# A dense plan by a running slot number, with every dense unit whole in one slot

## The chip, the cores and the metric

The kernel runs on one core of a Trainium2 chip. The metric is the device time of one launch in microseconds. Engines are named as in the profile: PE is TensorE's matmuls and PEld its weight loads, DVE is VectorE, ACT is ScalarE, POOL is GpSimd, SP is SyncE, which only issues transfers. ACTq is ACT's instruction queue.

## The reference

Two transformer-like blocks on x of 4 batches, 1024 tokens, 512 features:

```python
tp = silu(time_emb) @ Wt + bt                       # 6 vectors of 512 per batch
h = layernorm(x, g1, be1) * (1 + scale_msa) + shift_msa
q, k, v = heads(h @ Wqkv + bqkv)                    # 16 heads of 32
attn = softmax(q k^T / sqrt(32)); h = (attn v) @ Wproj + bproj
x = x + gate_msa * h                                # end of the attention stage
h = layernorm(x, g2, be2) * (1 + scale_mlp) + shift_mlp
x = x + gate_mlp * (gelu(h @ W1 + b1) @ W2 + b2)
# second block: masked two-way MLP and an MLP with tanh-gelu, each with its own layernorm and gate
```

Everything is float32 at the ends. Inside, each float32 operand is held as a high and a low 16-bit part, and a product is three matmuls (high by high, high by low, low by high).

## The kernel before

The program has two stages. `attention` writes x after the first residual to DRAM, and `feed_forward` does the three MLPs on it. The change touches `attention` alone.

Attention goes batch by batch (four windows, `window(b)` on each engine), in a window head by head (`h` of 16), and in a head by eight slots (`r` of 8). So there are 512 slots. In one slot PE does, in this order:

- a pair of score matmuls into `s_max` (L543), for the row maxima of the head after this one, three steps ahead,
- two score matmuls into `s_exp` (L560), which ACT turns into exponentials `p32` (L758),
- 16 small matmuls into `pv` (L581, L583) with the exponentials of three slots ago (`LAG = 3`), which need their low part `p_lo`. POOL makes seven of the eight low parts of a head (L852), DVE the eighth (L1002),
- in some slots a piece of "dense" work, which is all the rest: it belongs to the window but not to a head.

In slots 5 and 6 the `s_max` pair comes after `pv`, and in slot 5 a one-row matmul of the maxima (L550) stands before it. In slot 3 a dense piece comes first, ahead of `s_max`, and in all others last.

DVE takes in one slot: what empties a dense unit finished in the slot before (`split_bg` L957, L962, L967, or `gated_product` L991, or `use_late`), then the row maximum (`take_max`, L996), in slot 0 the low part of the eighth pair (`low_part`, L1002), in slots 2 and 6 the sum and the reciprocal of a finished half of `pv` (`take_pv`, L1011 and L1013). The `pv` matmuls of slots 3 and 7 wait for these, those of slot 2 for the low part. In heads 1 and 2 it also does the layernorm statistics of the next batch (L944). ACT first empties the finished dense unit (`empty_bg`, L686: the high part), then does the two exponentials; DVE's split waits for that high part. All engines run their lists in order.

Dense work of a window `b`, in units that each fill the one PSUM buffer `bg`:

- `o` (8 units): transposes of the last batch's attention output, four transposes each (L435),
- `p` (8): its projection, 13 matmuls (L460, L463); DVE multiplies by the gate and POOL adds the residual (L822),
- `x` (8): transposes of the next batch's normalised tokens,
- `qk` (16) and `v` (8): the next batch's q, k and v, 12 matmuls of 512 columns or 24 of 256 (L442, L452),
- in window 0, instead of `o` and `p`, 11 `a` units (float32 rows of the condition matrices, L470) and 3 `c` units (their transposes).

Window 3 has no next batch, so only `o` and `p`. Which unit stands in which slot is a table by hand (`later`, `late_places`, `p_places`, `STARTS`): the units `o` and `x` take one slot each, eight in a row in head 0 and in head 4, and every other unit is cut in two halves in neighbouring slots, from slots 0, 3 and 6 of a head. A unit can start only when `bg` was emptied of the one before.

SP stores the residual rows and loads new ones at places in the same table of heads (`window` of SP), and at the start of each head it loads the operands of the head three later.

Of the kernel before, what the change touches and what calls it, by code (L numbers as in the profile page):

```python
# [34 lines left out]
NB = 4  # L35
L = 1024
D = 512
H = 16
# [44 lines left out]
def attention(nc, ctx, t, dram):  # L83
# [66 lines left out]
    def work(i):  # L150
# [3 lines left out]
    later = {5: [("qk", 0, 0), ("qk", 4, 0), ("qk", 0, 1)], 6: [("qk", 4, 1), ("qk", 1, 0), ("qk", 5, 0)],  # L154
             7: [("qk", 1, 1)], 8: [("qk", 5, 1)],
             9: [("v", 0, 0), ("v", 0, 1)], 10: [("qk", 2, 0), ("qk", 6, 0), ("v", 0, 2)],
             11: [("qk", 2, 1), ("qk", 6, 1)], 12: [("v", 0, 3)],
             13: [("v", 1, 0), ("v", 1, 1), ("v", 1, 2)], 14: [("v", 1, 3), ("qk", 3, 0), ("qk", 7, 0)],
             15: [("qk", 3, 1), ("qk", 7, 1)]}
    late_places = {h: [("a", d) for d in range(3 * h, min(3 * h + 3, len(late_units)))] for h in range(4)}  # L160
    p_places = {1: [("p", 0), ("p", 1), ("p", 2)], 2: [("p", 3), ("p", 4), ("p", 5)], 3: [("p", 6), ("p", 7)]}
    STARTS = {1: (3,), 2: (3, 6), 3: (0, 3, 6)}

    dense, order, bg_at, sp_at = [], [], {}, {}
    for b in range(NB):
        places = {**(p_places if b else late_places), **(later if b + 1 < NB else {})}
        mine = {}
        for h in range(H):
            if (h == 0 and b) or (h == 4 and b + 1 < NB):
                for r in range(8):  # L170
                    mine[h, r] = (("o" if h == 0 else "x", r // 4, r % 4), 0, 1)
            elif h in places:
                for at, task in zip((0, 3) if h == H - 1 else STARTS[len(places[h])], places[h]):
                    for part in range(2):
                        mine[h, at + part] = (task, part, 2)
                    if task[0] == "a" and late_units[task[1]][1] % 3 == 1 and late_units[task[1]][0] == "ada":
                        mine[divmod(8 * h + at + 2, 8)] = (("c", late_units[task[1]][1] // 3), 0, 1)
            for r in range(8):
                if (h, r) in mine and mine[h, r][1] == 0:
                    task = mine[h, r][0]  # L180
                    bg_at[b, task] = len(order)
                    order.append((b, task))
                    if task[0] not in ("p", "a", "c"):
                        sp_at[b, task] = len(sp_at)
        dense.append(mine)
# [75 lines left out]
    def filled(b, h, r, slots=1):  # L261

        h, r = divmod(8 * h + r - slots, 8)
        task, part, parts = dense[b].get((h, r), (None, 0, 0))
        return task if part == parts - 1 else None
# [20 lines left out]
    with nc.Block() as block:  # L286

        @block.sync
        def _(sp):
# [59 lines left out]
            def window(b):  # L349
# [9 lines left out]
                for h in range(H):  # L359
# [11 lines left out]
                    if b == 0:  # L371
                        for _, d in late_places.get(h, ()):
                            after_late(d)
                        if h == 4:
                            sp.wait_ge(bias_out, 3 * 16)
                            sp.wait_ge(gates_out, 7 * 16)
                    else:
                        for n in {1: (0, 1, 2), 2: (3,)}.get(h, ()):
                            sp.wait_ge(x1_ready, (b - 1) * 8 + n + 1)
                            store_x1(b, n)  # L380
                            sp.wait_ge(x1_out[n], (b - 1) * 32 + 16)
                            load_x(b, n + 4)
                        if h == 3:
                            for n in range(4, 8):
                                sp.wait_ge(x1_ready, (b - 1) * 8 + n + 1)
                                store_x1(b, n)
                        if h == 4:
# [40 lines left out]
        def _(pe):  # L428
# [50 lines left out]
            def late_piece(d, part):  # L479
                kind, u = late_units[d]  # L480
                w = late_stage[d % 2]
                if part == 0:
                    pe.wait_ge(late_in[d % 2], 16 * (d // 2 + 1))
                halves = range(2 * part, 2 * part + 2)
                return batch_rows(bg[0:NB, :], w, bv4 if kind == "att" else sil, halves)

            def dense_piece(b, h, r):
                task, part, parts = dense[b][h, r]
                kind, n = task[0], bg_at[b, task]
                out = bg  # L490
                if part == 0 and n:
# [9 lines left out]
                if kind == "a":  # L501
                    mm = late_piece(task[1], part)
# [12 lines left out]
                elif kind == "p":  # L515
                    if task[1] % TG == 0 and part == 0:
                        pe.wait_ge(bg_lo, sp_at[b, ("o", task[1] // TG, 3)] + 1)
                    if task[1] == 0 and part == 0:
                        pe.wait_ge(gate_in, b * 32)
                    mm = projection(out[:], task[1], range(2 * part, 2 * part + 2))  # L520
                elif kind == "qk":
                    if part == 0 and task[1] == 0:
                        pe.wait_ge(bg_lo, sp_at[b, ("x", task[2], 3)] + 1)
                    mm = cols_product(out[:], task[1], task[2], range(2 * part, 2 * part + 2))
                else:

                    mm = rows_product(out[:, 256 * part:256 * part + 256], 2 * task[2] + part, U_QKV + 2,
                                      slice(256 * task[1], 256 * task[1] + 256), range(KC))
                if part == parts - 1:
                    mm.then_inc(bg_full, 1)  # L530
# [281 lines left out]
        def _(pool):  # L812
# [11 lines left out]
            def normalise(b, h, half):  # L824

                n = 2 * h + half
                if n == 0 and b:
                    pool.wait_ge(bg_full, bg_at[b, ("o", NT - 1, KC - 1)] + 1)
# [753 lines left out]
```

## Time and profile before

| what | us |
|---|---|
| median of 3 runs (2779.3 to 2779.66) | 2779.33 |
| the profiled execution | 2778.36 |
| its span | 2776.6 |
| window 0 of attention (131.5 to 456.2) | 324.7 |
| window 1 (to 762.2) | 306.0 |
| window 2 (to 1066.0) | 303.8 |
| window 3 (to 1320.4) | 254.4 |

The windows are taken from one instruction: the 1024 exponentials of L758 are two per slot and sixteen per head, so the start of every 16th marks a head and of every 256th a window. What comes before 131.5 us is the first batch's preparation, and what follows 1320.4 us the last projection and then the feed-forward stage.

### The profile page before, as it was taken

The numbers are of one execution on the slowest core, as the hardware profiler recorded it, in microseconds if no ns is written. First come the engines' busy times: TensorE is split into PE (matmuls) and PEld (weight loads), VectorE is DVE, ScalarE is ACT, GpSimd is POOL, SyncE is SP. The second block draws the span as 40 slices with busy tenths as digits, with TensorE's granted clock in tenths as the row PEclk, the third lists the DMA queues.
The fourth block names the chain that finished last, engine by engine and source line by source line (L and its number), as shares of the span: only waits on it lengthen the run. The fifth ranks groups of instructions, "written<-read, shape, count | busy, mean of one in ns | idle before, by whom it ended". The sixth has DMA issues, their size and how long they took to land.

```text
span 2776.6 us, 47073 instructions
## 1 busy us (share of the span) xinstructions
PE 2577.7 (93%) x19022; PEld 1312.1 (47%) x19228; DVE 1706.7 (61%) x2466; ACT 988.1 (36%) x1722; POOL 1182.5 (43%) x791
## 2 busy tenths in 40 slices
PE   8788998999988999988599999999999999999997
PEld 3334555555545555444244444444444444444443
DVE  4477777777777777786365565336553365533654
ACT  4235555555546555566242122111121111211221
POOL 1056886978787877999300211003110031100310
PEclk9899999999999999999799999999999999999999
DMA  3141102211130102210342000100010000100001
GB/s 139 54 143 35 28 21 81 64 24 24 37 101 26 24 24 61 79 25 13 114 167 91 8 8 31 39 0 8 8 37 33 1 8 8 54 16 1 8 8 68
DMA packets 47479, 119.45 MB, mean 43 GB/s; under 512 B 10031, under 2 KB 10183, under 8 KB 41854
## 3 DMA queue, kind: packets, MB, share of 16 engines
q1 hardware_dynamic: 46238, 116.26, 12.9%
q8 instruction: 156, 2.56, 0.4%
q14 instruction: 61, 0.50, 0.1%
q10 hardware_dynamic: 1024, 0.13, 0.0%
HBM read 72.04 MB, written 18.96 MB: 33 GB/s over the span
## 4 chain that ended last, share of the span: by engine, by line
PE 49%; DVE 1%; issue 0%; DMA 0%; POOL 0%; DVEq 0%; POOLq 0%
PE hid L1279 24%; PE acc L1294 24%; PE tp L1259 2%; DMA fx<-x_dram 0%; DVE fh_lo L1414 0%; DVE fh_hi L1412 0%; DVE fgated L1467 0%; DVE fstats L1435 0%; DVE wf_lo L1423 0%; DVE xn L1450 0%; POOL frstd L1380 0%; DVE fx L1470 0%; DVE fmv L1440 0%; DVE fvar_eps L1442 0%; DVEq L1468 0%
## 5 line engine op out<-in xcount | busy, mean ns | idle before, releaser
L852 POOL TENSOR_TENSOR p_lo<-p 128x1024 f16<-128x1024 f32 x448 | 866.5, 1951 | 329.0 <-ACT p L758 328.3
L758 ACT ACTIVATE p<-s_exp 128x512 f32<-128x512 f32 x1024 | 562.7, 596 | 478.0 <-PE s_exp L560 469.1
L996 DVE TENSOR_REDUCE neg_max<-s_max 128x1 bf16<-128x1024 f32 x512 | 621.6, 1220 | 155.4 <-PE s_max L543 144.5
L1329 ACT ACTIVATE fr<-hid,cols 128x512 f32<-128x512 f32 x256 | 176.0, 688 | 967.2 <-PE hid L1279 965.3
L1380 POOL TENSOR_TENSOR frstd<-fvar_eps,minus_half 128x4 f32<-128x4 f32 x25 | 25.6, 1023 | 1073.0 <-DVE fvar_eps L1442 1073.0
L1412 DVE CAST a_hi<-fr 128x512 f16<-128x512 f32 x256 | 123.3, 482 | 566.3 <-ACT fr L1329 566.2
L1279 PE MATMUL hid<-fh_hi,wf_hi 128*128 128x512 f16 x1024 | 389.1, 380 | 6.6 <-DVE fh_lo L1414 6.6
L1279 PE MATMUL hid<-fh_hi,wf_lo 128*128 128x512 f16 x1024 | 388.9, 380 | 4.0 <-issue 0.2
L1294 PE MATMUL acc<-wf_hi,a_lo 128*128 128x512 f16 x1024 | 388.1, 379 | 2.9
L1294 PE MATMUL acc<-wf_hi,a_hi 128*128 128x512 f16 x1024 | 388.1, 379 | 0.0
L1294 PE MATMUL acc<-wf_lo,a_hi 128*128 128x512 bf16 x968 | 366.9, 379 | 0.0
L1279 PE MATMUL hid<-fh_lo,wf_hi 128*128 128x512 bf16 x952 | 361.3, 380 | 0.0
L581 PE MATMUL pv<-v_all,p 128*128 128x65 f16 x4096 | 302.9, 192 | 54.9 <-DVE inv_l L1013 26.9
L543 PE MATMUL s_max<-k_st,q_st 96*128 96x512 f16 x1024 | 314.2, 392 | 21.5 <-DVE neg_max L996 13.2
L581 PEld LDWEIGHTS pv<-v_all,p 128*128 128x128 bf16 x4096 | 270.0, 98 | 132.7 <-POOL p_lo L852 57.9
L560 PE MATMUL s_exp<-q_st,k_st 97*128 97x512 f16 x1024 | 325.9, 390 | 3.8 <-DMA q_st<-mrow 1.9
L583 PE MATMUL pv<-v_all,p_lo 128*128 128x33 f16 x4096 | 294.0, 180 | 0.0
L583 PEld LDWEIGHTS pv<-v_all,p_lo 128*128 128x128 f16 x4096 | 253.7, 97 | 49.6 <-issue 3.6
L1414 DVE TENSOR_TENSOR a_lo<-fr,a_hi 128x512 bf16<-128x512 f32 x256 | 197.2, 770 | 8.8
L560 PEld LDWEIGHTS s_exp<-q_st,k_st 97*128 97x128 f16 x1024 | 100.3, 99 | 169.9 <-ACT p L758 68.4
L1279 PEld LDWEIGHTS hid<-fh_hi,wf_hi 128*128 128x128 f16 x1024 | 100.4, 98 | 125.3 <-issue 8.1
L1279 PEld LDWEIGHTS hid<-fh_hi,wf_lo 128*128 128x128 bf16 x1024 | 100.4, 98 | 121.5 <-issue 1.1
(192 smaller groups left out, 2993.5 us busy)
## 6 DMA issues: line engine op xcount, KB each, us to landing
fx<-x_dram SPq DMA_DIRECT2D x10, 1024.0 KB, 4.8
fgates<-in_w SPq DMA_DIRECT2D x10, 1024.0 KB, 4.8
xt<-in_x SPq DMA_DIRECT2D x8, 1024.0 KB, 9.1
q_st<-qk_hi SPq DMA_DIRECT2D x128, 64.0 KB, 2.0
k_st<-qk_hi SPq DMA_DIRECT2D x128, 64.0 KB, 2.0
xr<-in_x SPq DMA_DIRECT2D x32, 256.0 KB, 3.7
x_dram<-xr SPq DMA_DIRECT2D x32, 256.0 KB, 2.4
out<-fx SPq DMA_DIRECT2D x8, 1024.0 KB, 5.1
```

The lines of the kernel that those rows point to most:

```text
L543: mm = nc.tensor.matmul(s_max[(SM_USES * h + i) % 2][:, j, :], q[0:STACK, i * P:(i + 1) * P], k[0:STACK, j * TILE:(j + 1) * TILE], start=T ...
L560: nc.tensor.matmul(s_exp[i % 2][:], k_st[h % NST][0:STACK + 1, kc * P:(kc + 1) * P], q_st[h % NST][0:STACK + 1, half * TILE:(half + 1) * T ...
L581: nc.tensor.matmul(pv[:, g, 0:VW], hi[:, 2 * at + 1:2 * (at + P):2], v_all[:, h, kc, 0:VW], start=(r % 4 == 0 and c == 0 and g == 0), stop ...
L583: mm = nc.tensor.matmul(pv[:, g, HD:VW], p_lo[r % RING][:, c, g * P:(g + 1) * P], v_all[:, h, kc, HD:VW], start=False, stop=(r % 4 == 3 an ...
L758: nc.scalar.activation(p32[:, r % RING, i % 2, :], s_exp[i % 2][:], ACT.Exp, scale=SCALE).then_inc(exp_done, 1)
L852: nc.gpsimd.tensor_tensor(p_lo[r % RING][:].rearrange("p c n -> p (c n)"), flat, flat.bitcast(BF16)[:, 1::2], ALU.subtract).then_inc(lo_po ...
L996: nc.vector.tensor_reduce(neg_max[:, e, i:i + 1], s_max[(SM_USES * h + i) % 2][:], AX_XY, ALU.max, negate=True).then_inc(sm_free, 1)
L1279: mm = nc.tensor.matmul(hid[m % 2][:], w[:, un, kc, col:col + P], a[u][:, kc, :], start=(kc == 0 and k == 0), stop=(kc == KC - 1 and k == 2))
L1294: mm = nc.tensor.matmul(acc[g][:], a[m % 4][:, g * P:(g + 1) * P], w[:, un, kc, :], start=(m == 0 and k == 0), stop=(last and k == 2))
L1329: nc.scalar.activation(r32[n % 4][:], src, func, bias=bias, scale=scale).then_inc(r32_full, 1)
L1412: nc.vector.tensor_copy(hi, r32[n % 4][:]).then_inc(split_hi, 1)
L1414: nc.vector.tensor_tensor(lo, r32[n % 4][:], hi, ALU.subtract).then_inc(split_done, 1)
```

## The change

The table by hand is replaced by a list of units in order and a running slot number `at` over the 128 slots of a window. In windows 0 to 2 a unit of `o` or `x` takes one slot and leaves one free, so they stand in every second slot. Every other unit is done whole in one slot, with two slots without dense work behind it; near the end of a window the last gap is left out. `x` starts at slot 37 or later. In window 3 the `o` units stand five slots apart (those of all token tiles for one chunk of features before the next chunk), the `p` units nine. SP's stores, loads and waits, and the wait of POOL's `normalise`, follow the new places.

```diff
-    later = {5: [("qk", 0, 0), ("qk", 4, 0), ("qk", 0, 1)], 6: [("qk", 4, 1), ("qk", 1, 0), ("qk", 5, 0)],
...
-    late_places = {h: [("a", d) for d in range(3 * h, min(3 * h + 3, len(late_units)))] for h in range(4)}
-    p_places = {1: [("p", 0), ("p", 1), ("p", 2)], 2: [("p", 3), ("p", 4), ("p", 5)], 3: [("p", 6), ("p", 7)]}
-    STARTS = {1: (3,), 2: (3, 6), 3: (0, 3, 6)}
+    o_tasks = [("o", u, fc) for u in range(NT) for fc in range(KC)]
+    x_tasks = [("x", u, fc) for u in range(NT) for fc in range(KC)]
+    p_tasks = [("p", n) for n in range(GPB)]
+    a_tasks = [("a", d) for d in range(len(late_units))]
+    qkv_tasks = [("qk", c, u) for u in range(NT) for c in (0, KC)] + \
...
     for b in range(NB):
-        places = {**(p_places if b else late_places), **(later if b + 1 < NB else {})}
         mine = {}
+        if b + 1 < NB:
+            tasks = (o_tasks + p_tasks if b else a_tasks) + x_tasks + qkv_tasks
+        else:
+            tasks = sorted(o_tasks, key=lambda task: task[2]) + p_tasks
+        at = 0 if b + 1 < NB else 1
+        for task in tasks:
+            if task == x_tasks[0]:
+                at = max(at, 4 * 8 + 5)
+            width = 1 if task[0] in ("o", "x") else 2
+            mine[divmod(at, 8)] = task
+            ended[b, task] = at
+            if task[0] == "a" and late_units[task[1]][1] % 3 == 1 and late_units[task[1]][0] == "ada":
+                mine[divmod(at + 2, 8)] = ("c", late_units[task[1]][1] // 3)
+            if b + 1 < NB:
+                at += width + (1 if at + width + 1 < 8 * H - 1 else 0)
+            else:
+                at += 5 if task[0] == "o" else 9
...
-                        for n in {1: (0, 1, 2), 2: (3,)}.get(h, ()):
+                        for n in range(GPB):
+                            if (ended[b, ("p", n)] + 4) // 8 != h:
+                                continue
                             sp.wait_ge(x1_ready, (b - 1) * 8 + n + 1)
                             store_x1(b, n)
-                            sp.wait_ge(x1_out[n], (b - 1) * 32 + 16)
-                            load_x(b, n + 4)
...
-                        if h == 4:
+                        if h == (14 if last else 7):
                             for n in range(4):
                                 sp.wait_ge(x1_out[n], (b - 1) * 32 + 32)
...
-                    mm = projection(out[:], task[1], range(2 * part, 2 * part + 2))
+                    mm = projection(out[:], task[1], range(KC))
...
-                    mm = cols_product(out[:], task[1], task[2], range(2 * part, 2 * part + 2))
+                    mm = cols_product(out[:], task[1], task[2], range(KC))
...
-                if n == 0 and b:
-                    pool.wait_ge(bg_full, bg_at[b, ("o", NT - 1, KC - 1)] + 1)
+                if h % KC == 0 and b:
+                    pool.wait_ge(bg_full, bg_at[b, ("o", half, h // KC)] + 1)
```

The plan of windows 1 and 2, before and after, one row per head and one place per slot (a and b are the halves of a unit; a dot is a slot without dense work):

```
head  before                                    after
 0    o   o   o   o   o   o   o   o             o   .   o   .   o   .   o   .
 1    pa  pb  .   pa  pb  .   pa  pb            o   .   o   .   o   .   o   .
 2    pa  pb  .   pa  pb  .   pa  pb            p   .   .   p   .   .   p   .
 3    .   .   .   pa  pb  .   pa  pb            .   p   .   .   p   .   .   p
 4    x   x   x   x   x   x   x   x             .   .   p   .   .   p   .   .
 5    qka qkb .   qka qkb .   qka qkb           x   .   x   .   x   .   x   .
 6    qka qkb .   qka qkb .   qka qkb           x   .   x   .   x   .   x   .
 7    .   .   .   qka qkb .   .   .             qk  .   .   qk  .   .   qk  .
 8    .   .   .   qka qkb .   .   .             .   qk  .   .   qk  .   .   qk
 9    .   .   .   va  vb  .   va  vb            .   .   qk  .   .   qk  .   .
10    qka qkb .   qka qkb .   va  vb            v   .   .   v   .   .   v   .
11    .   .   .   qka qkb .   qka qkb           .   v   .   .   qk  .   .   qk
12    .   .   .   va  vb  .   .   .             .   .   qk  .   .   qk  .   .
13    va  vb  .   va  vb  .   va  vb            v   .   .   v   .   .   v   .
14    va  vb  .   qka qkb .   qka qkb           .   v   .   .   qk  .   .   qk
15    qka qkb .   qka qkb .   .   .             .   .   qk  .   .   qk  .   .
```

In window 0 the eleven `a` units stay in heads 0 to 3, `x` stands in the odd slots from slot 5 of head 4 to slot 3 of head 6, and `qk` starts in slot 5 of head 6.

On DVE, in head 8 of window 1 before, from the end of head 7. The names: `neg_max` is the maximum of a slot, `qk_lo` the split of a dense unit, `p_lo3` the low part of the eighth pair, `o_sum1` and `inv_l1` what the `pv` matmuls of slot 3 wait for.

```order
L996 TENSOR_REDUCE neg_max<-s_max0 128x1
L1002 TENSOR_TENSOR p_lo3<-p32 128x1024
L996 TENSOR_REDUCE neg_max<-s_max1 128x1
L996 TENSOR_REDUCE neg_max<-s_max0 128x1
L1011 TENSOR_REDUCE o_sum1<-pv 128x128
L1013 RECIPROCAL inv_l1<-pv 128x4
L996 TENSOR_REDUCE neg_max<-s_max1 128x1
L996 TENSOR_REDUCE neg_max<-s_max0 128x1
L962 SCALAR_TENSOR_TENSOR qk_lo<-bg,qk_bias_att,qk_hi 128x512
```

The same place of DVE after, slots 0 to 4 of head 8.

```order
L1001 TENSOR_REDUCE neg_max<-s_max0 128x1
L1007 TENSOR_TENSOR p_lo3<-p32 128x1024
L1001 TENSOR_REDUCE neg_max<-s_max1 128x1
L967 SCALAR_TENSOR_TENSOR qk_lo<-bg,qk_bias_att,qk_hi 128x512
L1001 TENSOR_REDUCE neg_max<-s_max0 128x1
L1016 TENSOR_REDUCE o_sum1<-pv 128x128
L1018 RECIPROCAL inv_l1<-pv 128x4
L1001 TENSOR_REDUCE neg_max<-s_max1 128x1
```

A split now stands in slot 2 of this head, ahead of the maximum and of `o_sum1`. In every third head of the `qk` and `v` part a split stands in this way in slot 2, and in every third one in slot 0 ahead of `p_lo3` and in slot 6 ahead of `o_sum0`.

On DVE around the transposes of `x` in window 1, before (head 4, from slot 1); `h_lo` is the split of an `x` unit.

```order
L957 SCALAR_TENSOR_TENSOR h_lo0<-bg,ln_a_att,h_hi0 128x512
L996 TENSOR_REDUCE neg_max<-s_max1 128x1
L957 SCALAR_TENSOR_TENSOR h_lo0<-bg,ln_a_att,h_hi0 128x512
L996 TENSOR_REDUCE neg_max<-s_max0 128x1
L1011 TENSOR_REDUCE o_sum1<-pv 128x128
L1013 RECIPROCAL inv_l1<-pv 128x4
L957 SCALAR_TENSOR_TENSOR h_lo0<-bg,ln_a_att,h_hi0 128x512
L996 TENSOR_REDUCE neg_max<-s_max1 128x1
```

And after (head 5, from slot 1).

```order
L962 SCALAR_TENSOR_TENSOR h_lo0<-bg,ln_a_att,h_hi0 128x512
L1001 TENSOR_REDUCE neg_max<-s_max0 128x1
L1001 TENSOR_REDUCE neg_max<-s_max1 128x1
L1016 TENSOR_REDUCE o_sum1<-pv 128x128
L1018 RECIPROCAL inv_l1<-pv 128x4
L962 SCALAR_TENSOR_TENSOR h_lo0<-bg,ln_a_att,h_hi0 128x512
```

Where a split stood in every slot, it now stands in every second one, and the eight of `x` reach over two heads.

## Rows read from the trace of the kernel before

**Rows 1.** The page: the span, and busy time of each engine.

```profile
span 2776.6 us, 47073 instructions
PE 2577.7 (93%) x19022; PEld 1312.1 (47%) x19228; DVE 1706.7 (61%) x2466; ACT 988.1 (36%) x1722; POOL 1182.5 (43%) x791
```

**Rows 2.** Stretches: from:to and length, busy by engine, clock share, DMA; the windows.

```profile
131.50:456.20 324.70, 296.41 (x3041) 154.75 (x3057) 245.43 (x299) 166.38 (x320) 232.57 (x147) 0.97 0.18 53
456.20:762.20 306.00, 280.61 (x3107) 162.64 (x3129) 234.13 (x281) 170.42 (x329) 242.14 (x156) 0.98 0.16 45
762.20:1066.00 303.80, 279.16 (x3105) 162.25 (x3128) 233.38 (x281) 170.15 (x326) 242.16 (x156) 0.98 0.16 46
1066.00:1320.40 254.40, 216.38 (x2662) 119.28 (x2668) 191.03 (x212) 147.06 (x277) 238.33 (x149) 0.97 0.15 44
```

**Rows 3.** Stretches: heads 0, 4, 6, 7 and 8 of window 2.

```profile
762.20:783.90 21.70, 17.43 (x199) 11.12 (x198) 15.69 (x20) 13.17 (x26) 14.77 (x9) 0.92 0.40 144
...
843.60:867.30 23.70, 18.07 (x185) 11.26 (x182) 16.86 (x21) 16.39 (x32) 16.79 (x12) 0.89 0.12 34
...
887.40:907.30 19.90, 18.94 (x202) 10.22 (x202) 14.74 (x16) 10.63 (x22) 13.85 (x9) 1.00 0.09 21
907.30:923.60 16.30, 14.05 (x171) 7.35 (x169) 14.06 (x16) 9.47 (x20) 14.74 (x9) 1.00 0.13 31
923.60:938.30 14.70, 13.71 (x177) 7.53 (x177) 12.27 (x15) 9.52 (x19) 13.63 (x8) 1.00 0.11 28
```

**Rows 4.** Stretches: window 0, heads 0 to 3; window 3, heads 0 to 4, and one later.

```profile
131.50:235.00 103.50, 92.72 (x719) 34.53 (x719) 75.48 (x105) 38.53 (x73) 59.84 (x39) 0.92 0.33 110
...
1066.00:1163.50 97.50, 88.02 (x937) 48.63 (x944) 73.46 (x82) 49.08 (x94) 82.50 (x53) 0.95 0.26 81
...
1183.30:1198.00 14.70, 12.13 (x162) 6.61 (x161) 12.04 (x14) 9.05 (x17) 14.70 (x10) 1.00 0.12 30
```

**Rows 5.** Groups by line: busy us, mean ns of one, idle before, releasers.

```profile
L852 POOL TENSOR_TENSOR p_lo<-p 128x1024 f16<-128x1024 f32 x448 | 866.5, 1951 | 329.0 <-ACT p L758 328.3
L996 DVE TENSOR_REDUCE neg_max<-s_max 128x1 bf16<-128x1024 f32 x512 | 621.6, 1220 | 155.4 <-PE s_max L543 144.5
L758 ACT ACTIVATE p<-s_exp 128x512 f32<-128x512 f32 x1024 | 562.7, 596 | 478.0 <-PE s_exp L560 469.1
L822 POOL TENSOR_TENSOR xr<-gated,xr 128x512 f32<-128x512 f32 x24 | 37.3, 1555 | 0.0
L962 DVE SCALAR_TENSOR_TENSOR qk_lo<-bg,qk_bias_att,qk_hi 128x512 f16<-128x512 f32 x48 | 36.0, 751 | 55.5 <-ACT qk_hi L686 55.5
L686 ACT ACTIVATE qk_hi<-bg,qk_bias_att 128x512 f16<-128x512 f32 x48 | 33.1, 689 | 32.0 <-PE bg L442 32.0
```

**Rows 6.** Timeline of PE: start, length, instruction, wait; head 7, window 2.

```profile
911.39 0.20 PE L581 MATMUL pv<-v_all,p 128*128 128x65 f16 x1 [1.07 <-DVE p_lo L1002]
...
914.61 0.59 PE L543 MATMUL s_max<-k_st,q_st 96*128 96x512 f16 x2
915.04 0.60 PE L560 MATMUL s_exp<-q_st,k_st 97*128 97x512 f16 x2
915.91 0.38 PE L442 MATMUL bg<-h_hi,wa_hi 128*128 128x512 f16 x1
...
917.21 0.60 PE L560 MATMUL s_exp<-q_st,k_st 97*128 97x512 f16 x2
...
918.32 0.60 PE L543 MATMUL s_max<-k_st,q_st 96*128 96x512 f16 x2
...
922.22 0.19 PE L581 MATMUL pv<-v_all,p 128*128 128x65 f16 x1 [0.94 <-DVE inv_l L1013]
```

**Rows 7.** Timeline of DVE: heads 7 and 8 of window 2.

```profile
909.14 2.19 DVE L1002 TENSOR_TENSOR p_lo<-p 128x1024 f16<-128x1024 f32 x1
...
921.57 0.41 DVE L1011 TENSOR_REDUCE o_sum<-pv 128x128 f32<-128x256 f32 x1
...
924.43 1.22 DVE L1002 TENSOR_TENSOR p_lo<-p 128x1024 f16<-128x1024 f32 x1
```

## What was predicted for the change

> **What bounds the kernel now.** I read the page first: span 2776.6, PE 93% busy in it, POOL 43%, DVE 61% [rows 1]. The change touches attention alone, so I cut that into its windows: 324.7, 306.0, 303.8 and 254.4 us [rows 2]. POOL works 232.6 to 242.2 in each of them. Then heads of window 2 [rows 3]. Head 8, with one dense unit, takes 14.7; POOL's list of a head is seven low parts of 1.95, with two small products, and in a plain head of window 3 POOL is busy for 14.70 of 14.70 [rows 4, 5]. That is a floor for every head, whatever the dense work. A head with three `qk` units takes 19.9 and POOL is busy for 13.9 of it: there PE sets the time. Head 0 (eight `o`) takes 21.7 and head 4 (eight `x`) 23.7, far above both engines' work (POOL 14.8 and 16.8): they wait for a chain through ACT and DVE.
>
> PE's price of a slot comes from its timeline [rows 6]: `s_max` 0.43 (914.61 to 915.04), `s_exp` and `pv` 0.87 (to 915.91), together 1.30; half a `qk` unit 1.30 (to 917.21), so a unit is 2.6. Slot 5 has the row of maxima beside it, 0.15 to 0.24 (917.21 to 918.32 is 1.11 where 0.87 is due). A head is 8 x 1.30 + 0.2 = 10.6, with three units 18.4. The measured 19.9 holds 1.5 of stalls.
>
> **What the change takes away.** No instruction goes or comes, apart from the starts of halves. All is order. Spreading `o` and `x` cuts the crowding: one unit per two slots costs PE 4 x 0.5 + 10.6 = 12.6 a head, under the floor of 14.7. Head 4 also had a granted clock share of 0.89, head 0 0.92, against 1.00 in heads 6 to 8 [rows 3]: the engine idled for the chain and fell to 1.2 GHz; that should go.
>
> **What it adds: waits of `pv` for DVE.** `pv` of slots 2, 3 and 7 wait for DVE, and DVE's list puts the split of the last unit ahead. Before, units started in slots 0, 3 and 6, and a half in slot 3 comes first, so it covers the wait; slot 6 covers that of slot 7. After, every third head is as before (units in 0, 3, 6), the next has them in 1, 4, 7, the next in 2 and 5. I went through these 24 slots with the durations of the rows. Let T be the end of a unit on PE. ACT starts 0.2 later and takes 0.69, DVE's split 0.75, the maximum 1.22 [rows 5], and from the start of `o_sum` to the `pv` behind it 0.65 (921.57 to 922.22, rows 6 and 7): T + 3.5. PE comes there at T + 1.30 + 0.87 = T + 2.2.
>
> - Units in 0, 3, 6: the whole unit in slot 3 leaves ACT late (its exponentials of slot 3, the high part 0.69, those of slot 4, at 0.55 to 0.6 each), and `s_exp` and the row of maxima in slot 5 wait: 1.2. Head 19.7 to 19.9.
> - Units in 1, 4, 7: slot 3 waits 1.3 (the chain above), slot 7 1.2 (the trace has this one where slot 6 holds no unit: 0.94, rows 6), slots 1 and 6 0.6 for DVE and ACT. Head 10.6 + 7.8 + 3.4 = 21.8.
> - Units in 2, 5: slot 2 waits 1.6 for the low part behind the split in slot 0 (the trace has it in head 7, after a unit in slot 7: 1.07 plus the matmuls' tail, rows 6), slot 7 1.4, slots 4 and 5 0.7. Head 10.6 + 5.2 + 3.8 = 19.6.
>
> Sum 61.1 for three heads with eight units. The same working gives 19.67 for the three-unit head that measured 19.9, so I add 1%: 61.7, and 185 for nine heads with 24 units. From below: one unit more costs about 1.8 between measured heads (two-unit heads near 18.1, by (19.9 + 16.3)/2, three-unit 19.9), so 8/3 units at the old rate are 19.3 a head, 174 in all. From above: each wait 0.3 longer, 192. I take 185, since two of the waits stand in the trace as they are.
>
> One wait hangs on DVE's low part, which took 2.19 at 909.14 with POOL's in progress, and 1.22 at 924.43 with none [rows 7]. The Trainium skill (SBUF — State Buffer, Who interferes with whom) says that a DVE operation with both inputs in SBUF and a GpSimd operation lock each other out, and that the first to start keeps the port. By it the slot 2 wait is 1.6; were the low part always 1.22, it would be 0.6, and nine heads give back 9 us: 2786. The trace agrees with the rule, in its 2.19.
>
> **The sum by window.**
>
> - Windows 1 and 2, heads 0 and 1 (`o`). By hand, DVE and POOL set the pace: 14.8 for the first; the second also has the layernorm statistics on DVE, which I put at 3.7 (an estimate: no row shows it), and DVE starts it late: 18.5. Sum 33.3, between 29.4 (floor) and 37.
> - Heads 2 to 4 (`p`). POOL's residual is 1.56 each [rows 5]: 3 x 14.7 + 8 x 1.56 + 2.8 (layernorm on POOL, an estimate) = 59.4; PE: 3 x 10.6 + 8 x 2.8 + 3.6 of stalls = 57.8. Both near each other: 62, between 59.4 and 65. Before, heads 1 to 3 ran 783.9 to 843.6, 59.7 [rows 3].
> - Heads 5 and 6 (`x`): 14.8 and then 16.5, as DVE enters the second 0.75 late: 31.3, between 29.4 and 36.
> - Heads 7 to 15: 185. Before, heads 5 to 15 ran 867.3 to 1066.0, 198.7.
> - Window 1 or 2: 311.6, against 306.0 and 303.8: +5.6 and +7.8. The two heads saved from the dense part bring 13.7, while `o` and `x` take 64.6 where they took 45.4.
> - Window 0: heads 0 to 3 hold the same `a` units; a few waits for `bg` between neighbours go, 103.5 [rows 4] to 101 (97 to 107). Head 4 with two `x` 15.5, heads 5 and 6 34, the rest, with 23 units, 183. Sum 333.5, +8.8.
> - Window 3: heads 0 to 4 took 97.5 [rows 4] and now 5 x 14.7 = 73.5; but eight residuals of 1.56 go into later heads that POOL bounds, +12.4, and some units fall on bad slots (head 7 against head 8, 1.6, rows 3), +4.5: 247.4, -7.0.
>
> Sum +15.2. Outside the windows nothing changes: the feed-forward stage reads x as before. SP's stores come a head later, with over ten heads to go; its `load_stacks` runs three heads ahead. I price them at nothing; if SP were late, head starts would wait. So 2778.4 + 15.2 = 2793.6 for a profiled execution, and the median before is 1 above its own: 2795.
>
> **Rivals.**
>
> 1. The spread works: waits on DVE overlap with each other, dense heads keep the old rate (174 instead of 185, three windows, -33) and `o` and `x` heads sit on the floor (-5.2, -5.2, -2.5 over the windows, rounded -14). Then 2748, and half of this 2771. For it: POOL is busy 242 of 304, so an even load could come near; and window 3 gets faster in any case. Against it: the 1.07 and 0.94 of rows 6 are there in the trace, and dense heads have no slack. Faster.
> 2. The gains and losses cancel (dense heads at 20.0 a head): 2779.
> 3. TensorE's clock. In head 4 a share of 0.89 over 23.7 us is 5.2 at 1.2 GHz, which costs 2.6. Were this to come in each head with units in 2 and 5 (nine), it is +23: 2818. Against it: heads 7 and 8 have waits of 1.07 and 0.94 at a share of 1.00. The Trainium skill (TensorE: Matmul & The Clock Gate, What's actually happening) says that the clock halves when the array has been idle; by that rule short waits between dense slots do nothing, and the trace agrees.
> 4. The change doesn't spread what counts: the `p` heads turn out the limit, as POOL has both residuals and low parts there: 66 a window, 2803.
>
> **How the numbers follow.** Two medians of this kernel differ by under 0.2% (5.6 us) with no change. My forecast (2785 to 2812) has 0.50, rival 1 0.30, rival 2 0.13, rivals 3 and 4 0.07 together. So faster 0.30, within 0.2% 0.13, slower 0.57. The range reaches down into rival 1: 2755 to 2818; the likeliest's own is 2785 to 2812.
>
> **What would show it.** Window 3 near 247; windows 1 and 2 above 306; head 0 and head 5 of them near 15; the heads from 7 on in a pattern of three, 19.9, 22, 20; in the second a PE wait for `inv_l` before `pv` in slot 3 of over 1 us, in the third one for `p_lo` of DVE in slot 2. Clock share near 1.00 in the `o` and `x` heads. I am wrong if the heads with units in 1, 4, 7 take under 20.5, or if the `o` and `x` heads take over 18.

## The result and the profile after

The change makes the kernel a little faster, by 0.7%: 2761.36 us in the median of four runs (2756.77 to 2765.86), against 2779.32 before; the ratio is 0.9934, interval 0.9922 to 0.9946. A second set of five runs of the same kernel gave 2759.19 and 0.9926 (0.9913 to 0.9940). Forecast were 2795 and "slower" as the likeliest, so the direction came out the other way. The time lies inside the stated range (2755 to 2818) only because that reached down into rival 1.

The profiled execution after has a span of 2755.0, 21.6 below the one before. The page's first lines:

```profile
span 2755.0 us, 47279 instructions
PE 2584.1 (94%) x19228; PEld 1309.2 (48%) x19228; DVE 1694.2 (61%) x2466; ACT 993.8 (36%) x1722; POOL 1201.3 (44%) x791
```

The work is the same, as [rows 1] shows beside it; PE's count differs by records that one trace lacks. The windows after, as stretches (from:to and length, busy time by engine, clock share, DMA), which answer to [rows 2]:

```profile
132.80:456.60 323.80, 297.30 (x3058) 156.01 (x3058) 249.06 (x300) 167.62 (x321) 238.62 (x147) 0.98 0.19 58
456.60:753.30 296.70, 277.27 (x3129) 160.23 (x3128) 228.91 (x280) 172.50 (x329) 246.74 (x156) 1.00 0.14 40
753.30:1049.00 295.70, 276.99 (x3130) 160.21 (x3129) 228.83 (x281) 172.37 (x327) 247.47 (x156) 1.00 0.16 47
1049.00:1294.20 245.20, 214.14 (x2670) 117.59 (x2668) 184.91 (x212) 147.15 (x278) 238.99 (x149) 0.97 0.16 47
```

Window by window: -0.9, -9.3, -8.1 and -9.2, with +1.3 ahead of window 0 and +4.6 behind window 3: -21.6. The clock share of windows 1 and 2 went from 0.98 to 1.00.

Heads 0, 1, 5, 6, 7, 8 and 9 of window 2 after:

```profile
753.30:767.30 14.00, 13.01 (x178) 8.27 (x177) 13.26 (x17) 11.19 (x22) 12.85 (x8) 1.00 0.74 258
767.30:782.60 15.30, 13.13 (x178) 8.31 (x177) 14.97 (x21) 11.32 (x21) 15.30 (x10) 1.00 0.20 63
843.30:857.40 14.10, 13.05 (x178) 8.26 (x177) 13.39 (x17) 11.40 (x21) 13.60 (x10) 1.00 0.16 44
857.40:872.10 14.70, 13.31 (x179) 8.24 (x178) 13.99 (x18) 11.50 (x22) 14.70 (x10) 1.00 0.12 29
872.10:891.50 19.40, 18.95 (x198) 10.11 (x197) 13.26 (x17) 10.78 (x20) 16.28 (x11) 1.00 0.07 18
891.50:911.80 20.30, 19.27 (x203) 10.27 (x202) 14.77 (x16) 10.55 (x20) 14.79 (x9) 1.00 0.09 23
911.80:931.10 19.30, 17.10 (x186) 8.87 (x183) 14.62 (x17) 10.20 (x20) 14.79 (x9) 1.00 0.10 25
```

The sixteen `o` and `x` units now take 29.3 and 28.8 us in four heads, where they took 21.7 and 23.7 in two [rows 3]. In those two heads PE waited 3.5 and 5.5 us for DVE to empty `bg`; in the four no such wait of PE is left. Heads 2 to 4 (`p`) take 60.7 (782.6 to 843.3), 1.0 more than heads 1 to 3 before. Heads 7 to 15 take 176.9, where the same 24 units stood in eleven heads and took 198.7. Sum -8.1 for window 2. (In window 1 heads 0 and 1 took 13.7 and 16.7, 1.1 more than in window 2.)

### The profile page after: what moved, and what is told of

Its sections match the earlier page's. It is cut to its first block, busy times and chain, and to the rows that moved or that the text cites. A ratio compares the mean times of both kernels' runs of the same rounds, so it can differ in the third digit from the quotient of the medians.

```text
span 2755.0 us, 47279 instructions
## 1 busy us (share of the span) xinstructions
PE 2584.1 (94%) x19228; PEld 1309.2 (48%) x19228; DVE 1694.2 (61%) x2466; ACT 993.8 (36%) x1722; POOL 1201.3 (44%) x791
## 4 chain that ended last, share of the span: by engine, by line
PE 50%; DVE 1%; DMA 0%; issue 0%; POOL 0%; DVEq 0%; POOLq 0%
PE hid L1284 24%; PE acc L1299 24%; PE tp L1264 2%; DMA fx<-x_dram 0%; DVE fh_lo L1419 0%; DVE fh_hi L1417 0%; DVE fgated L1472 0%; DVE fstats L1440 0%; DVE wf_lo L1428 0%; DVE xn L1455 0%; POOL frstd L1385 0%; DVE fx L1475 0%; DVE fmv L1445 0%; DVE fvar_eps L1447 0%; DVEq L1473 0%
## 5 line engine op out<-in xcount | busy, mean ns | idle before, releaser
L857 POOL TENSOR_TENSOR p_lo<-p 128x1024 f16<-128x1024 f32 x448 | 883.4, 1992 | 285.1 <-ACT p L763 284.4
L1284 PE MATMUL hid<-fh_lo,wf_hi 128*128 128x512 bf16 x1024 | 389.1, 380 | 0.0
L1299 PE MATMUL acc<-wf_lo,a_hi 128*128 128x512 bf16 x1024 | 388.1, 379 | 0.0
L548 PE MATMUL s_max<-k_st,q_st 96*128 96x512 f16 x1024 | 309.2, 387 | 18.5 <-DVE neg_max L1001 9.3
```

The source lines that it names most:

```text
L548: mm = nc.tensor.matmul(s_max[(SM_USES * h + i) % 2][:, j, :], q[0:STACK, i * P:(i + 1) * P], k[0:STACK, j * TILE:(j + 1) * TILE], start=T ...
L857: nc.gpsimd.tensor_tensor(p_lo[r % RING][:].rearrange("p c n -> p (c n)"), flat, flat.bitcast(BF16)[:, 1::2], ALU.subtract).then_inc(lo_po ...
L1284: mm = nc.tensor.matmul(hid[m % 2][:], w[:, un, kc, col:col + P], a[u][:, kc, :], start=(kc == 0 and k == 0), stop=(kc == KC - 1 and k == 2))
L1299: mm = nc.tensor.matmul(acc[g][:], a[m % 4][:, g * P:(g + 1) * P], w[:, un, kc, :], start=(m == 0 and k == 0), stop=(last and k == 2))
```

## The experiments

Each run below changes one thing in the changed kernel, unless it says otherwise. The ratio behind each time is to the kernel before, measured beside it. The theories at the start. A: crowding of `o` and `x` cost (each unit waits for PE, ACT and DVE in turn), and spreading them is the gain; and the prediction's extra waits are smaller, since a unit in slot 7 covers one of them. The description ahead of the prediction is wrong there: the code says `first = r % 4 == LAG`, which is true in slots 3 and 7, so in both a dense piece stands ahead of `s_max`. Rival: whole units with two free slots behind are the gain, wherever `o` and `x` stand.

**Slot 7 last.**

```diff
-                        first = r % 4 == LAG and (h, r) in dense[b]
+                        first = r == LAG and (h, r) in dense[b]
```

> The changed kernel, but a dense unit in slot 7 stands last in its slot (only slot 3 keeps it first). Theory A (a unit that stands first in slot 7 covers the wait of pv for inv_l, which the prediction overlooked): the heads with units in 1, 4, 7 (20.3 us in the changed kernel's window 2) go to about 21.5, and windows 1 and 2 from 296 to about 300; the whole about 10 to 14 us slower than the changed kernel, near 2773. Rival (the wait is covered anyway, and the prediction's error was elsewhere): these heads stay at 20.3 and the time at 2761.

2773.84, ratio 0.9970 (0.9961 to 0.9980). Windows 1 and 2 took 300.1 and 299.1, 3.4 more each. Window 0 grew by more, to 333.3 from 323.8, mostly in heads 1, 3 and 6, and that is not taken apart. Head 8 of window 2 (units in 1, 4, 7), as a stretch:

```profile
903.70:924.90 21.20, 19.08 (x196) 10.07 (x198) 14.62 (x16) 10.77 (x21) 14.79 (x9) 1.00 0.16 39
```

and PE's timeline (start, length, instruction, wait) in its slot 7:

```profile
921.00 0.19 PE L586 MATMUL pv<-v_all,p 128*128 128x65 f16 x1 [0.93 <-DVE inv_l L1018]
```

The head goes from 20.3 to 21.2, and the wait that the prediction put there is there with 0.93. So this step of the prediction was wrong by the order in the code, and is worth 0.9 in such a head.

**Halves in the changed plan.** Units of `a`, `p`, `qk` and `v` in two halves in the slots `at` and `at + 1`, with the code of `dense_piece` of before.

```diff
-            mine[divmod(at, 8)] = task
-            ended[b, task] = at
+            parts = 1 if width == 1 or at % 8 == 7 and False else 2
+            for part in range(parts):
+                mine[divmod(at + part, 8)] = (task, part, parts)
+            ended[b, task] = at + parts - 1
...
```

(The condition with `and False` is never true: `a`, `p`, `qk` and `v` always have two parts here.)

> The changed kernel's plan, but units of a, p, qk and v in halves in the slots at and at+1, so one free slot behind. Theory A (the gain is from o and x in every second slot and from the emptier window 3; whole units bring little): windows 1 and 2 within 3 us of the changed kernel's 296, time 2755 to 2770. Rival (whole units with two free slots behind are the gain): windows 1 and 2 back at 304, time near 2779.

2731.47, ratio 0.9817 (0.9792 to 0.9842): outside both expectations, 30 us faster than the changed kernel. The windows took 320.0, 284.8, 289.6 and 246.8. Window 2 is 4.8 above window 1 by its first two heads alone (16.8 and 18.3 us, at clock shares of 0.90 and 0.81, where window 1 had 13.7 and 16.7 at 1.00). Heads 7, 8 and 9 of window 2:

```profile
858.80:878.20 19.40, 18.98 (x203) 10.34 (x205) 13.40 (x16) 10.62 (x21) 16.32 (x11) 1.00 0.08 20
878.20:896.20 18.00, 17.62 (x187) 9.18 (x187) 14.73 (x17) 10.14 (x20) 14.79 (x9) 1.00 0.09 22
896.20:914.40 18.20, 17.64 (x190) 9.53 (x191) 12.80 (x16) 10.81 (x20) 14.64 (x9) 1.00 0.10 23
```

A triple of heads with the same eight units takes 55.6 in place of 59.0. Whom PE waited for in heads 7 to 15 of window 2, in the changed kernel (columns: who for whom, us in total, times, the longest):

```profile
PE pv L586 <- DVE inv_l L1018: 5.0, 6, 1.0
PE pv L586 <- DVE p_lo L1007: 3.2, 3, 1.1
PE s_exp L565 <- ACT p L763: 0.6, 3, 0.2
```

and in the run with halves:

```profile
PE s_exp L570 <- ACT p L768: 0.7, 3, 0.2
PE bg L452 <- DVE qk_lo L972: 0.3, 1, 0.3
```

The waits of `pv` are gone, 8.2 of the 10.1 us by which these nine heads differ (176.9 against 166.8 in this window). Read from the places: with halves at (1, 2), (4, 5), (7, 0), (2, 3), (5, 6), a half stands ahead of each `pv` that waits for DVE's reciprocal, and where a unit ends in slot 7, a half in the next slot 1 gives DVE the time for its low part before the `pv` of slot 2. So the change holds two parts of opposite sign. Theory B, from here on: the plan is the gain, and whole units are a loss.

**`o` and `x` packed.** `p` starts in head 2 and `qk` in head 7, as in windows 1 and 2 of the changed kernel; heads 1 and 6 have no dense work. (A plan with everything behind `o` and `x` moved up, so that the last two heads of a window were empty, was planned first and gave no time.)

```diff
             if task == x_tasks[0]:
-                at = max(at, 4 * 8 + 5)
+                at = 5 * 8
+            if task == qkv_tasks[0]:
+                at = 7 * 8
+            if task == p_tasks[0] and b + 1 < NB:
+                at = 2 * 8
...
-                at += width + (1 if at + width + 1 < 8 * H - 1 else 0)
+                at += 1 if width == 1 else width + (1 if at + width + 1 < 8 * H - 1 else 0)
```

> The changed kernel, but o stands eight in a row in head 0 (head 1 empty) and x eight in a row in head 5 (head 6 empty); p from head 2, qk and v from head 7 and window 3 as changed. Theory A (crowding costs through the chain PE, ACT, DVE): heads 0 and 1 together 36 to 38 us in place of 29 to 30, heads 5 and 6 together 37 to 39 in place of 28.8; windows 1 and 2 near 312, time near 2795. Rival (the transposes cost the same in pairs of heads, and the gain comes from p, qk and v): both sums within 2 us, time near 2761.

2794.32, ratio 1.0047 (1.0033 to 1.0062). Windows 1 and 2 took 314.1 and 313.9. Heads 0, 1, 5 and 6 of window 2:

```profile
773.10:794.80 21.70, 16.44 (x194) 10.70 (x193) 16.12 (x21) 13.17 (x25) 14.68 (x9) 0.96 0.48 166
794.80:810.30 15.50, 12.83 (x162) 6.97 (x161) 14.57 (x17) 9.06 (x18) 14.09 (x9) 0.94 0.21 65
870.90:892.60 21.70, 17.63 (x199) 11.31 (x198) 16.27 (x20) 13.75 (x25) 15.32 (x11) 0.92 0.09 26
892.60:910.10 17.50, 14.16 (x162) 7.62 (x160) 13.20 (x15) 9.11 (x18) 14.79 (x9) 0.80 0.13 31
```

37.2 and 39.2 in place of 29.3 and 28.8, all else in the window equal, as theory A said: the spread is worth 17 to 18 us a window in this frame. With `o` and `x` packed the changed plan is slower than the kernel before, so without the spread the change would be a loss. Two things come with the packing and were not separated. PE waits for DVE's split before the next transposes (4.0 us in heads 5 and 6). And the clock share falls, to 0.92 in the head of the packed `x` and 0.80 in the one behind it, which took 17.5 with no dense work in it. By these shares (an estimate) 10.5 us of the two heads are at 1.2 GHz, which costs up to 5 of the 10.4 us.

**Window 3 packed.** `o` in eight slots of head 0, in the order of the kernel before, `p` every third slot from head 1.

```diff
-            tasks = sorted(o_tasks, key=lambda task: task[2]) + p_tasks
-        at = 0 if b + 1 < NB else 1
+            tasks = o_tasks + p_tasks
+        at = 0
...
-                at += 5 if task[0] == "o" else 9
+                at += 1 if task[0] == "o" else 3
```

> The changed kernel, but window 3 is packed: o in eight slots of head 0, p from head 1 every third slot, nothing behind. Theory A: the dense work of window 3 is hidden under POOL's 14.7 us a head only where it is spread; packed it costs the 9 us again, window 3 at 253 to 255 where it was 245.2, time near 2770. Rival (the 9 us come from the smoother SP stores or from elsewhere): window 3 stays within 2 us of 245.

Window 3 took 256.2, 11 more than in the changed kernel:

```profile
1050.20:1306.40 256.20, 216.64 (x2662) 118.71 (x2668) 189.38 (x212) 147.26 (x278) 238.34 (x149) 0.97 0.16 45
```

2765.98, ratio 0.9950 (0.9931 to 0.9968). The window is 1.2 over the upper end expected; the whole grew by 4.6 alone, as the stretch behind window 3 was 3.9 shorter in this profile (see the last section). Heads 0 to 3 took 84.5 us where the changed kernel's took 57.6, and heads 4 to 13 nearly all 14.7. PE's waits in heads 0 to 3 are for DVE and POOL (3.5 for `h_lo`, 1.6 for `o_rows`, 2.5 for `p_lo` and `inv_l`), none for a transfer, so the rival on SP's stores, which move with the plan too, has no support. In window 3 the gain is the spread.

**Whole units in the table of before.** One entry for each unit, in the slot of its first half.

```diff
-                    for part in range(2):
-                        mine[h, at + part] = (task, part, 2)
+                    mine[h, at] = (task, 0, 1)
```

> The kernel before with its table by hand, but each unit of a, p, qk and v whole in the slot of its first half. Theory B (from the run with halves: a whole unit costs, since it leaves a slot's wait of pv for DVE uncovered and delays ACT): the three-unit heads go from 19.9 to 20.2 or more, a window with next batch from 304 to 307 to 315; time 2785 to 2800. Rival (whole units cost only where the running plan puts them in slots 1, 2, 4 and 5): the table has them in 0, 3 and 6, and the time stays within 5 us of 2779.

2792.93, ratio 1.0049 (1.0035 to 1.0062). Neither expectation holds as written: the time is what B said, the three-unit heads went the other way, 19.9 to 19.5. The windows took 331.8, 307.3, 307.7 and 252.5 (+7.1, +1.3, +3.9, -1.9); heads with one or two units grew in windows 0 to 2 (14.7 to 15.4, 16.3 to 16.9, 18.0 to 18.4). So whole units in slots 0, 3 and 6 gain 0.4 in a full head and cost 0.4 to 0.7 in an emptier one, more in the `p` head with two (18.7 to 19.8) and in the last head of windows 1 and 2 (18.2 to 19.0 and 20.0). Half of the loss is in window 0, where heads 0 to 3, with whole `a` units, took 105.8 for 103.5, and head 4, with `x`, 26.0 for 22.6.

**DVE's order, with whole units.** The low part first in slot 0, and in slots 2 and 6 the sum and the reciprocal ahead of the split.

```diff
+                        if r == 0 and (h or b):
+                            low_part(*before, 7)
+                        if not (r in (LAG - 1, LAG + 3)):
+                            empty()
                         step = max_step(h, r, last)
...
                         if r == LAG + 3:
                             take_pv(b, h, 0)
+                        if r in (LAG - 1, LAG + 3):
+                            empty()
```

(`empty()` is the block that empties `bg`, in a function.)

> The changed kernel, but on DVE the low part of slot 0 stands ahead of the split, and in slots 2 and 6 the split stands behind o_sum and inv_l. Theory B (the splits ahead of what pv waits for are what whole units lose): heads 8, 11, 14 go from 20.3 to about 19.3, heads 9, 12, 15 from 19.3 to about 17.6; heads 7 to 15 from 177 to about 169; time near 2735. Rival (the loss of whole units is PE's and ACT's burst, not DVE's order): these heads stay within 0.3 us and the time near 2761.

Heads 7, 8 and 9 of window 2:

```profile
882.40:901.80 19.40, 18.79 (x195) 10.12 (x197) 13.27 (x17) 10.79 (x20) 15.52 (x11) 1.00 0.07 18
901.80:921.20 19.40, 19.15 (x202) 10.31 (x204) 13.89 (x17) 10.58 (x20) 14.27 (x9) 1.00 0.10 24
921.20:939.80 18.60, 16.80 (x183) 8.92 (x182) 12.59 (x16) 10.16 (x20) 13.80 (x9) 1.00 0.11 27
```

Head 8 falls by 0.9, as expected within 0.1, head 9 by 0.7 where 1.7 were expected. Heads 7 to 15 took 172.2, nearly half of the way from 176.9 to 166.8. The rest is new waits: PE's for `inv_l` fall from 5.0 to 2.2 and those for `p_lo` vanish from the list, and its `s_max` now waits 2.0 for `neg_max`. The time stayed at 2760.60 (0.9923, interval 0.9896 to 0.9950), which is the rival's figure by chance. Windows 1 and 2 took 294.0 and 293.2, as the `p` heads and those of `o` and `x` grew by about 2 in sum, and window 0 grew to 333.1 from 323.8. In heads 0 to 3 of window 0 (105.6 for 95.5) PE now waited 1.8 and 1.6 us for the DVE work that empties the `a` and `c` units, and the clock share was 0.87 to 0.94 in heads 1 to 3 where it was 1.00; what else is in it is not taken apart. So of the 10.1 us that whole units cost in heads 7 to 15, 4.7 hang on DVE's order, shown for `qk` and `v`; the other half is not taken apart further.

**DVE's order, with halves.** The same edit on the run with halves.

> The run with halves in the changed plan (2731), with DVE's new order of the run beside it. Theory B: in halves the waits of pv were covered already, so it changes little: heads 7 to 15 stay within 2 us of 167, time 2720 to 2735. Rival (DVE's order costs with halves too): another 8 us a window, time near 2705.

2792.03, ratio 1.0041 (1.0030 to 1.0053). Both expectations missed: 60 us slower than with halves alone. A unit in halves ends one slot later and the next starts where it did, so there is one slot less between them, and a split put behind `o_sum` holds the one `bg` buffer. Over windows 1 and 2 (302.3 and 306.8 us, 34.7 more in sum) PE's waits for `bg` came to 33.2 us, against 2.8 with halves alone. In head 8 of window 2 PE waited here:

```profile
944.42 0.39 PE L452 MATMUL bg<-h_hi,wa_hi 128*128 128x512 f16 x1 [2.38 <-DVE qk_lo L972]
```

**The changed kernel again.**

> The changed kernel once more, with more rounds, for the spread of its time and for the last stretch behind window 3, which took 1460.8 us in its first profile and 1456 in four others. Theory: the 4.6 us are TensorE's clock, at its lower level in part of the last projection in that one execution; a second profile has 1456 to 1457 there, with heads within 0.3 us of the first. Rival: they belong to the changed kernel, and come again.

The windows took 325.1, 296.7, 295.7 and 244.1, heads within 0.3 of the first profile but for head 6 of window 0 (1.0 longer, at a clock share of 0.91 for 1.00) and head 12 of window 3 (1.2 shorter, at 0.89 for 0.80). The stretch behind window 3 took 1461.9 again, so the theory on it missed; see the last section.

**Whole units in slots 0, 3 and 6 only.**

```diff
             width = 1 if task[0] in ("o", "x") else 2
+            if width == 2 and b + 1 < NB and task[0] != "a" and at % 8 not in (0, 3, 6):
+                at -= 1
+            if task == ("v", 1, 0):
+                at = max(at, 13 * 8)
```

> The changed kernel with whole units, but in windows 1 and 2 (and for qk and v in window 0) p, qk and v only in slots 0, 3 and 6 of a head, head 12 left without dense work. Theory B (whole units lose in slots 1, 2, 4, 5 alone): full heads 19.4 each, heads 7 to 15 168 to 172 in place of 177, windows 1 and 2 288 to 292, time 2740 to 2750. Rival (only the number of units counts): 2761 as the changed kernel.

2746.71, ratio 0.9879 (0.9864 to 0.9894). The full heads of windows 1 and 2 took 19.4 to 19.5 each, but for head 15 (19.3 and 20.2); head 12, without dense work, took 16.2 and 15.4; heads 7 to 15 of window 2 took 171.9 (864.1 to 1036.0), at the upper end of what B said. Windows 1 and 2 as a whole took 293.2 and 294.3, 1 to 2 over the upper end expected, and window 0 318.0 for 323.8. With halves these nine heads are still 5 us shorter.

**Halves, but the `a` units whole.**

```diff
-            parts = 1 if width == 1 or at % 8 == 7 and False else 2
+            parts = 1 if width == 1 or task[0] == "a" else 2
...
```

> The run with halves in the changed plan (2731), but the eleven a units of window 0 whole as in the changed kernel. Theory (for the float32 a units the whole slot is better, as heads 0 to 3 took 95.5 whole and 101.9 in halves): window 0 from 320 to about 314, time about 2725. Rival (the difference of these heads is TensorE's clock in the first heads, not the units): 2731 again.

2724.89, ratio 0.9795 (0.9782 to 0.9809), the fastest of all. Window 0 took 313.6 (heads 0 to 3: 95.6, with halves 101.9), the expectation to 0.4. The rival missed on the time; in part it may hold: the clock share in heads 0 and 1 went from 0.83 and 0.94 to 0.85 and 1.00, worth at most 2.5 of the 6.3 (an estimate from the shares). PE's longest waits for `neg_max` there went from 3.9 and 3.8 us to 2.0 and 0.5. Windows 2 and 3 were 3.6 and 2.6 shorter too, though their instructions are those of the run with halves, so not all of the difference of two profiles is the edit.

```profile
132.60:446.20 313.60, 294.60 (x3042) 155.35 (x3058) 249.72 (x300) 167.64 (x321) 236.35 (x147) 0.98 0.19 59
446.20:731.00 284.80, 273.04 (x3105) 159.48 (x3128) 228.09 (x279) 172.60 (x329) 245.19 (x156) 1.00 0.15 42
731.00:1017.00 286.00, 273.25 (x3106) 159.48 (x3129) 229.60 (x281) 172.41 (x327) 245.20 (x156) 1.00 0.17 49
1017.00:1261.20 244.20, 212.02 (x2662) 117.76 (x2668) 189.42 (x213) 146.97 (x278) 239.19 (x149) 0.98 0.17 49
```

## Why the prediction was wrong

- **The direction.** The steps that failed are terms of the sum: the waits priced into the dense heads, and the pace of the `o` and `x` heads. Over the four windows the forecast was 43 us too high; 24 of these lie in heads 7 to 15 of windows 0 to 2, 12 in the `o` and `x` heads of windows 1 and 2. The prediction took 311.6 for windows 1 and 2; they took 296.7 and 295.7. In window 2 the miss of 15.9 is `o` 4.0 (29.3 for 33.3), `p` 1.3, `x` 2.5 (28.8 for 31.3) and the nine heads 8.1 (176.9 for 185). The forecast of +15.2 was a small difference of large sums, and misses of one sign turned it. Of its three kinds of dense head, those with units in 0, 3, 6 were forecast at 19.9 with the 1% and took 19.4, those in 1, 4, 7 at 22.0 and took 20.3, those in 2, 5 at 19.8 and took 19.3. The second is under the 20.5 that the prediction had named as its sign of being wrong. The 1% that it added to all three went the wrong way, and its own terms for the second add up to 3.1, or 3.7 with 0.6 in both slots, not to the 3.4 used.
- **"Slot 7 waits 1.2" in heads with units in 1, 4, 7.** False: slot 7 has its dense piece first, as slot 3 has. Head 21.8 forecast, 20.3 measured, and 21.2 with slot 7 last. Nine such heads: about 8 of the 43 us.
- **"Slot 3 waits 1.3" and "slot 2 waits 1.6", the waits of `pv` behind a split.** There, and the profile after shows them in heads 8 and 9:

```profile
899.49 0.19 PE L586 MATMUL pv<-v_all,p 128*128 128x65 f16 x1 [0.99 <-DVE inv_l L1018]
...
916.04 0.21 PE L586 MATMUL pv<-v_all,p 128*128 128x65 f16 x1 [1.07 <-DVE p_lo L1007]
...
929.84 0.19 PE L586 MATMUL pv<-v_all,p 128*128 128x65 f16 x1 [0.74 <-DVE inv_l L1018]
```

  The mechanism was right and the sizes were too large: 0.99 for 1.3, 1.07 with the matmuls' tail for 1.6, 0.74 for 1.4. For the first, from the end of the unit (896.12) to the `pv` behind it (899.49) it took 3.4 where 3.5 were forecast, and PE came there at 898.50, 2.4 behind the unit where 2.2 were forecast. The first of these two comes from how rows were added. DVE's rows overlap when they stand back to back:

```profile
897.04 0.75 DVE L967 SCALAR_TENSOR_TENSOR qk_lo<-bg,qk_bias_att,qk_hi 128x512 f16<-128x512 f32 x1 [0.26 <-ACT qk_hi L691]
897.71 1.22 DVE L1001 TENSOR_REDUCE neg_max<-s_max 128x1 bf16<-128x1024 f32 x1
898.84 0.41 DVE L1016 TENSOR_REDUCE o_sum<-pv 128x128 f32<-128x256 f32 x1
```

  A split listed with 0.75 lets the next start after 0.67, a maximum with 1.22 after 1.13. The prediction summed the lengths. Over a head with twelve to sixteen such operations this is about 1 us. The timeline that [rows 7] are taken from has it too, in lines not shown there: a split of 0.75 at 907.34 and the maximum behind it at 908.01.
- **"DVE and POOL set the pace" in `o` and `x` heads, 14.8 and 16.5 to 18.5.** The first was right or high (14.0, 14.1), the second too high (15.3 and 14.7 in window 2, 16.7 and 14.7 in window 1). The statistics in it were put at 3.7, and are four rows of 0.67 a head in the profile, 0.58 to 0.60 from one start to the next; the rest of DVE's list was summed by lengths as above. The second `x` head stands on POOL's floor: POOL is busy for 14.70 of 14.70. Two heads are even under the floor, 14.0 and 14.1: POOL's timeline has it idle at their start (1.3 and 0.5 us, for ACT's exponentials), so nothing was queued, and `LAG` lets PE run three slots ahead of it. The prediction used a floor of the long run for single heads.
- **Whole units cost.** Right in sign and in the waits named. That 10.1 us in heads 7 to 15 of window 2 (against the run with halves) is near the forecast's 11 (185 against 174) is luck: the two figures were 8 and 7 us above what the two runs took. And the comparison was with the old table, where the units also stood in halves but crowded into (0, 1), (3, 4), (6, 7), with neighbours in slots 7 and 0. That the plan with free slots between units is itself worth more than whole units lose was weighed only in part, in rival 1. The price of the spread had been put at 64.6 for `o` and `x` and measured 58.1.
- **Window 0, 333.5.** It took 323.8. Heads 0 to 3 took 95.5 where 101 were forecast; in heads 0 to 3 whole `a` units gain 6 over halves in the same plan (101.9, 95.6), where the prediction saw 2.5 in all, from waits for `bg`. In the old table whole `a` units lose 2.3 there, so the gain belongs to the new places as well. Heads 4 to 6 took 52.9 for 49.5, a miss of the other sign, and the rest 175.4 for 183.
- **Window 3, 247.4.** It took 245.2; the step held, and the run with window 3 packed showed 256.2.
- **The low part and POOL.** The Trainium skill's rule (SBUF — State Buffer, Who interferes with whom), that the first of the two engines to start keeps the port, was not tested by a run of its own. DVE's timeline after shows the low part in heads 8 and 9 long both times; POOL's had begun before it, at 892.67 and 913.01, which agrees with the rule:

```profile
893.21 2.44 DVE L1007 TENSOR_TENSOR p_lo<-p 128x1024 f16<-128x1024 f32 x1
...
913.79 2.19 DVE L1007 TENSOR_TENSOR p_lo<-p 128x1024 f16<-128x1024 f32 x1
```

- **Rival 1** (the spread works) was the nearest in direction; its condition, dense heads at 19.3 each and `o` and `x` on the floor, came with 19.7 and 14.5, and the time lies between its two figures, 2748 and 2771. **Rival 2** (dense heads at 20.0, no change in time) did not come. **Rival 3** (the clock) did not come: the share is 1.00 in every head of windows 1 and 2 after. **Rival 4**: `p` heads took 60.7, not 66.

## What to carry to other kernels

A change to a slot plan can hold a gain and a loss of the same size: run each part alone before the whole is kept or dropped (here the plan with halves is at 0.982 and the change at 0.993). Units that pass through three engines in turn want free slots between them; long units want to be cut so that a piece stands between one engine's result and the instruction that waits for it. Neither holds everywhere: the `a` units were better whole in this plan, so each kind is to be measured. When a chain is added up from a trace, take the distances between starts, not the lengths, and read from the code which instruction stands first in each slot before a wait is priced.

## What the runs showed of the hardware

Behind window 3 the span of a profile had, but for one run, one of two lengths: 1456 to 1458 in the kernel before and in the runs with slot 7 last, halves, window 3 packed, whole units in the table, DVE's order with whole units, and halves with whole `a`; 1461 to 1462 in both profiles of the changed kernel, with `o` and `x` packed and with units in 0, 3 and 6; 1460 in that with halves and DVE's new order. The difference is in the last projection, where the clock share differs. The changed kernel, its repeat and the kernel before, over it:

```profile
1309.00:1342.00 33.00, 29.91 (x118) 11.77 (x116) 8.07 (x12) 2.28 (x4) 8.86 (x7) 0.85 0.27 88
```

```profile
1309.00:1343.00 34.00, 30.91 (x118) 12.24 (x119) 7.64 (x12) 2.28 (x4) 8.85 (x7) 0.83 0.26 81
```

```profile
1335.00:1366.00 31.00, 26.02 (x116) 11.03 (x115) 8.11 (x12) 2.28 (x4) 10.12 (x8) 0.98 0.27 94
```

A clock share of 0.85 and 0.83 against 0.98. For a part of the stretch the matmuls of 512 columns stand 0.43 apart (1.2 GHz) in place of 0.22 (2.4 GHz), as PE's timeline of the changed kernel shows where the clock comes back:

```profile
1330.18 0.63 PE L470 MATMUL s_max<-wa_hi,h_lo 128*128 128x512 f16 x1
1330.61 0.63 PE L470 MATMUL s_max<-wa_hi,h_hi 128*128 128x512 f16 x1
...
1333.17 0.38 PE L470 MATMUL s_max<-wa_hi,h_hi 128*128 128x512 f16 x1
1333.39 0.38 PE L470 MATMUL s_max<-wa_lo,h_hi 128*128 128x512 bf16 x1
```

The instructions of the stretch are the same in all of these kernels. What decides it is open. It comes and goes with edits ahead of it, and costs about 4.5 us, a quarter of what this change brings.
